# Gate weights on other engines, one step less in the mid scale, and new instruction orders

**Profile.** The page is one execution under the profiler, slowest core; times in us unless marked ns, Lnnn a source line. Parts: engine busy times, 40 slices in busy tenths (PEclk is TensorE's granted clock), DMA queues, the critical chain, the costliest instruction groups (busy, mean ns, idle before and its releaser), DMA issues.

```text
span 117.9 us, 2007 instructions; the slowest of 8 cores (115.7 to 117.9 us)
## 1 busy us (share of the span) xinstructions
PE 99.4 (84%) x638; PEld 71.0 (60%) x642; DVE 90.5 (77%) x237; ACT 93.4 (79%) x172; POOL 52.6 (45%) x92
## 2 busy tenths in 40 slices
PE   0829877999999998799999995878697999995990
PEld 0718756675748656468768651334454778974980
DVE  1562905865799999799789979997999979999231
ACT  0995087999999999868949868989999899963640
POOL 7809044000006276949846722871604695008600
PEclk9999999999999999999999999999999999999999
DMA  1988997200000000000000000000000000020222
GB/s 13 261 214 197 267 320 181 43 1 3 3 4 3 3 1 6 0 0 3 0 0 6 0 3 0 0 0 0 0 0 0 6 0 0 3 89 0 89 94 89
DMA packets 7186, 5.60 MB, mean 48 GB/s; under 512 B 2680, under 2 KB 6904, under 8 KB 7176
## 3 DMA queue, kind: packets, MB, share of 16 engines
q1 hardware_dynamic: 7072, 5.43, 17.0%
q10 hardware_dynamic: 104, 0.05, 0.4%
HBM read 4.39 MB, written 1.05 MB: 46 GB/s over the span
## 4 chain that ended last, share of the span: by engine, by line
DVE 28%; ACT 22%; PE 17%; DMA 12%; POOL 11%; issue 7%; SPq 1%; DVEq 0%; POOLq 0%; ACTq 0%
DMA ctx_rows<-in_ctx 12%; PE bank L531 5%; ACT decay L790 4%; DVE mx L1381 4%; POOL rs L1031 4%; ACT q_heads L739 4%; ACT tok L764 3%; DVE hid L1365 3%; ACT xn L795 3%; DVE cmat L1254 3%; PE hidden L496 2%; DVE hid L1374 2%; DVE mid L1313 2%; PE bank L463 2%; POOL off L1064 2%
## 5 line engine op out<-in xcount | busy, mean ns | idle before, releaser
L463 PEld LDWEIGHTS bank<-vals,cmat 128*128 128x128 f32 x128 | 15.3, 192 | 2.9 <-issue 2.4
L1030 POOL TENSOR_SCALAR ve<-mv 128x1 f32<-128x1 f32 (+2 forms) x14 | 3.5, 248 | 29.5 <-DVE mv L1298 27.9
L449 PE MATMUL score<-q_heads,qk 128*128 128x512 f32 x32 | 16.3, 606 | 0.4 <-DVE cmat L1254 0.3
L463 PE MATMUL bank<-vals,cmat 128*128 128x33 f32 x128 | 15.1, 273 | 0.1
L1084 POOL TENSOR_SCALAR tok<-tok,q 128x1024 f32<-128x1024 f32 x8 | 8.9, 1124 | 13.2 <-DVE q L1392 13.2
L739 ACT ACTIVATE q_heads<-qk 32x256 f32<-32x256 f32 x32 | 13.2, 411 | 0.4
L850 ACT ACTIVATE hq<-bank 128x512 f16<-128x512 f32 x16 | 9.1, 603 | 4.3 <-PE bank L531 4.3
L496 PE MATMUL hidden<-xt,w1t 128*128 128x512 f16 x44 | 11.0, 379 | 1.7 <-DVE hid L1374 1.4
L1031 POOL TENSOR_TENSOR rs<-ve,half_neg 128x1 f32<-128x1 f32 (+2 forms) x14 | 11.0, 789 | 1.2
L1254 DVE SCALAR_TENSOR_TENSOR cmat<-score,decay 128x512 f32<-128x512 f32 x16 | 10.5, 674 | 0.5 <-PE score L449 0.5
L531 PE MATMUL bank<-ident_f,tok 128*128 128x128 f32 x64 | 8.9, 274 | 1.2 <-POOL tok L1084 0.8
(11 more groups left out here) (156 smaller groups left out, 257.8 us busy)
## 6 DMA issues: line engine op xcount, KB each, us to landing
x_in<-in_x SPq DMA_DIRECT2D x2, 512.0 KB, 7.8
ctx_rows<-in_ctx SPq DMA_DIRECT2D x2, 512.0 KB, 10.8
hid<-in_w SPq DMA_DIRECT2D x1, 1024.0 KB, 16.6
hid<-in_w SPq DMA_DIRECT2D x2, 512.0 KB, 14.0
out<-mid SPq DMA_DIRECT2D x2, 256.0 KB, 2.8
out<-mid SPq DMA_DIRECT2D x4, 128.0 KB, 1.7
keys<-parts SPq DMA_DIRECT2D x18, 2.0 KB
ln_row<-in_ln_scale SPq DMA_DIRECT2D x1, 128.0 KB, 5.9
```

Source lines behind the costliest of these rows:

```text
L449: pe.matmul(b_score[:, c, :], qk[:, i, KC + c, :], q_heads[:, i % RING, c].rearrange("p r s -> p (r s)"), start=True, stop=True).then_inc( ...
L463: mm = pe.matmul(b_cell[:, CELL * h:CELL * (h + 1)], cmat[:, i % 2, h // HALF, h % HALF, :], vals[:, i, h, :], start=True, stop=True)
```

**Timings so far.**

| | before |
|---|---|
| time, median of 3 runs | 120.29 us (119.92 to 120.55) |
| the profiled execution's own time | 119.65 us |
| its span, slowest of 8 cores | 117.9 us (115.7 to 117.9) |
| VectorE busy | 90.5 us, 77% |
| ScalarE busy | 93.4 us, 79% |
| TensorE matmul busy | 99.4 us, 84% |
| GpSimd busy | 52.6 us, 45% |
| DMA busy, first eight of 40 slices | tenths 1 9 8 8 9 9 7 2 |

**Task.**

```python
# per sequence: x, ctx are 128 tokens x 256; 8 heads of 32
q, k, v = layernorm(x), ctx, ctx
ifg = concat([q, k, v])                               # 128 x 768
ig, fg = (ifg @ igate_w.T + igate_b).T, (ifg @ fgate_w.T + fgate_b).T
cs = cumsum(log_sigmoid(fg))
log_D = where(tril, cs[:, :, None] - cs[:, None, :] + ig[:, None, :], -inf)
m = max(log_D, -1)
C = (q_h @ k_h.T / sqrt(32)) * exp(log_D - m)
h = (C / (max(abs(C.sum(-1)), exp(-m)) + 1e-6)) @ v_h
x = x + layernorm(h) * ln_scale                       # "mid"
# feed-forward: both linear layers with rows quantised to 8 bits, weights to -1, 0, 1
h = bit_linear(layernorm(x), w1)                      # 256 -> 1024
h = silu(depthwise_conv1d(h, conv_w, width=3) + conv_b)
out = x + bit_linear(h, w2)                           # 1024 -> 256
```

**Patch.** The gate weights are summed on GpSimd and placed on ScalarE instead of on VectorE. The factor 1024 of the mid scale goes into the deviation (`rstd`'s `unit`), so `scale_mid` has two steps for three. The feed-forward helpers take a group (list of sequences) and a chunk; the two groups stay at 4 sequences. Output 5 goes to the shared bank of outputs 0 to 4. The lists of all engines except the DMA queue's get a new order: among other things the decays of sequences 3 to 7 stand ahead of most weight and mid work, the spreads of heads earlier, the weight sums later, and the first mean and deviation of x ahead of the copy of the values.

```diff
+        LATE = 6
+        out_bank = [b_cell[:, n % 2 * D:(n % 2 + 1) * D] for n in range(LATE)]
+        out_bank += [hid_bank[n % 2][:, 0:D] for n in range(LATE, B)]
+        FFN = ((0, 1, 2, 3), (4, 5, 6, 7))
...
+            def place_gate_weights():                 # ScalarE, was VectorE
+                act.wait_ge(gate_tr, 1)
+                act.wait_ge(cleared, 1)
+                for k in range(2):
+                    at = (k + 1) * GROWS - HEADS
+                    ins = act.activation(gate_wt[:, :, at:at + HEADS], ..., ACT.Copy)
+                ins.then_inc(gate_ev, 1)
...
+            def gate_weights():                       # GpSimd, was VectorE
+                pool.wait_ge(gate_in, 16 * N_GATE)
+                pool.tensor_copy(gate_qc[:, 0:D], gate_raw[:, 0:D])
+                pool.tensor_tensor(gate_qc[:, D:2 * D], gate_raw[:, D:2 * D], gate_raw[:, 2 * D:], ALU.add)...
-                step(rstd(mv3, ve3, rs3, 2 * p, 2))
+                step(rstd(mv3, ve3, rs3, 2 * p, 2, XSCALE))
...
             def scale_mid(p, k):
-                    dve.tensor_scalar(deq3[:, lo:hi], mx3[:, lo:hi], TINY, XSCALE / 127.0, ALU.max,
+                    dve.tensor_scalar(deq3[:, lo:hi], mx3[:, lo:hi], TINY * XSCALE, 1.0 / 127.0, ALU.max,
                                       ALU.mult).then_inc(mid_step, 1)
-                elif k == 1:
-                    dve.reciprocal(inv3[:, lo:hi], deq3[:, lo:hi]).then_inc(mid_step, 1)
                 else:
-                    dve.tensor_scalar(q3[:, lo:hi], inv3[:, lo:hi], XSCALE, None, ALU.mult).then_inc(scale3, 1)
+                    dve.reciprocal(q3[:, lo:hi], deq3[:, lo:hi]).then_inc(scale3, 1)
...
 # ScalarE's list, head
             copy_qk(2)
+            spread_heads(0)
             copy_qk(3)
-            spread_heads(0)
             copy_qk(4)
             copy_qk(5)
+            spread_heads(1)
             log_sigmoid(0)
             copy_qk(6)
-            spread_heads(1)
+            spread_heads(2)
             copy_qk(7)
-            sum_weights(0)
+            spread_heads(3)
             floor_of(0)
-            sum_weights(1)
+            log_sigmoid(1)
             decays(0, 0)
             decays(0, 1)
-            sum_weights(2)
-            log_sigmoid(1)
+            sum_weights(0)
             decays(1, 0)
             decays(1, 1)
...
 # ScalarE's list, middle (new order)
+            decays(3, 1)
+            decays(4, 0)
+            decays(4, 1)
+            decays(5, 0)
+            round_weights(0)
+            decays(5, 1)
+            decays(6, 0)
+            round_weights(1)
+            decays(6, 1)
             norm_mid(0)
             norm_mid(1)
+            decays(7, 0)
+            decays(7, 1)
             copy_weights(0, 0)
             copy_weights(0, 1)
+            load_silu()
+            quantise_mid(0)
...
 # GpSimd's list
+            gate_weights()
+            rstd_x(0)
             copy_vals(0)
-            rstd_x(0)
             copy_vals(1)
             rstd_x(1)
```

More of the change, by code:

```diff
@@ L190, in build_program @@
         gate_q = sem("gate_q")
+        cleared = sem("cleared")
         gate_tr = sem("gate_tr")
@@ L273, in build_program, with tokens, chunk, chunk_bank @@
         UNIT = ((True, 0), (True, 1), (False, 0), (False, 1), (True, 2), (True, 3), (False, 2), (False, 3))
-        POOL_RIGHT = (1, 3, 5, 9, 11, 13)
-        DVE_RIGHT = [n for n in range(GROUPS * HC) if n not in POOL_RIGHT]
+        FFN = ((0, 1, 2, 3), (4, 5, 6, 7))
+        POOL_CHUNKS = ((1, 3, 5), (1, 3, 5))
+        POOL_RIGHT = [HC * q + c for q in range(len(FFN)) for c in POOL_CHUNKS[q]]
+        DVE_RIGHT = [n for n in range(len(FFN) * HC) if n not in POOL_RIGHT]
+        TURNS = [(i, half) for seqs in FFN for half in range(2) for i in seqs]
+        MAXIMA = [(i // 2, half) for seqs in FFN for half in range(2) for i in seqs[::2]]
+        def tokens(q):
+            at = FFN[q][0] % SEQS * S
+            return FFN[q][0] // SEQS, slice(at, at + len(FFN[q]) * S)
+        def chunk(q, c):
+            g, at = tokens(q)
+            return hid[:, g, c, at]
+        def chunk_bank(q, c):
+            return hid_bank[(HC * q + c) % 3][:, 0:len(FFN[q]) * S]
+        def by_seq(ap):
+            return ap.rearrange("p (b s) -> p b s", s=S)
         POOL_QUANT = (0, 1, 2, 3, 4, 5, 6, 7)
@@ L495, in hidden, with turn_hidden @@
                 for k in range(2 * KC):
-                    mm = pe.matmul(hid_bank[n % 3], w1t[:, k % KC, c * P:(c + 1) * P], xt[:, g, k, :],
+                    mm = pe.matmul(chunk_bank(q, c), w1t[:, k % KC, c * P:(c + 1) * P], xt[:, g, k, at],
                                    start=k == 0, stop=k == 2 * KC - 1)
                 mm.then_inc(hid_psum, 1)
[L500 to L506, removed]
+            def turn_hidden(i, half):
+                t = TURNS.index((i, half))
+                q = next(k for k in range(len(FFN)) if i in FFN[k])
+                last = HC * q + HC // 2 * (half + 1)
+                if i == FFN[q][0]:
+                    pe.wait_ge(right_done, len([n for n in DVE_RIGHT if n < last]))
+                    pe.wait_ge(right_added, len([n for n in POOL_RIGHT if n < last]))
                 if t >= 2:
@@ L512, in turn_hidden @@
                     pe.wait_ge(cmat_ready, 2 * B)
+                at = i % SEQS * S
                 for k in range(HC // 2):
                     mm = pe.transpose(tok_bank[t % 2][:, k * P:(k + 1) * P],
-                                      hid[:, g, HC // 2 * half + k, i * S:(i + 1) * S], ident_f[:])
+                                      hid[:, i // SEQS, HC // 2 * half + k, at:at + S], ident_f[:])
                 mm.then_inc(tok_psum, 1)
@@ L542, in ffn_out @@
                     pe.wait_ge(result, n)
-                elif n > 4:
-                    pe.wait_ge(left_done, GROUPS * HC)
+                elif n >= LATE:
+                    pe.wait_ge(left_done, len(FFN) * HC)
                     pe.wait_ge(right_done, len(DVE_RIGHT))
+                first, second = n < LATE and n % 2 == 0, n < LATE and n % 2 == 1
                 for c in range(HC):
                     mm = pe.matmul(out_bank[n], hq[:, c, i * S:(i + 1) * S], w2t[:, c, :],
-                                   start=c == 0 and n not in (1, 3), stop=c == HC - 1 and n not in (0, 2))
+                                   start=c == 0 and not second, stop=c == HC - 1 and not first)
                 mm.then_inc(ffn_psum, 1)
@@ L559, in _ @@
             turn_qk(4)
+            gate(2)
             turn_qk(5)
-            gate(2)
             gate(3)
+            gate(4)
             turn_qk(6)
+            gate(5)
+            turn_qk(7)
+            gate(6)
             score(0, 0)
[L565 to L569, removed]
+            gate(7)
             exponents(0, 0)
             exponents(0, 1)
-            turn_floor(0)
-            gate(7)
+            score(0, 1)
@@ L574, in _ @@
             exponents(1, 0)
             exponents(1, 1)
+            score(1, 0)
+            score(1, 1)
             values(0)
             exponents(2, 0)
-            score(1, 0)
             exponents(2, 1)
-            total_weights()
-            score(1, 1)
+            turn_floor(0)
             score(2, 0)
             exponents(3, 0)
+            score(2, 1)
+            values(1)
+            score(3, 0)
+            score(3, 1)
             exponents(3, 1)
-            values(1)
-            score(2, 1)
@@ L587, in _ @@
-            score(3, 0)
             exponents(4, 0)
             values(2)
+            score(4, 0)
             exponents(4, 1)
-            score(3, 1)
-            score(4, 0)
-            turn_floor(1)
-            score(4, 1)
-            values(3)
+            total_weights()
+            exponents(5, 0)
+            values(3)
+            exponents(5, 1)
+            exponents(6, 0)
+            score(4, 1)
+            turn_floor(1)
+            score(5, 0)
+            exponents(6, 1)
@@ L596, in _ @@
+            exponents(7, 0)
+            values(4)
+            score(5, 1)
+            score(6, 0)
+            exponents(7, 1)
             turn_weights(0, 0)
             turn_weights(0, 1)
-            score(5, 0)
+            values(5)
             turn_weights(0, 2)
-            score(5, 1)
-            values(4)
             turn_weights(0, 3)
+            score(6, 1)
+            score(7, 0)
             turn_weights(1, 0)
-            exponents(5, 0)
-            exponents(5, 1)
             turn_weights(1, 1)
+            values(6)
@@ L624, in _ @@
[L624 to L628, removed]
-            turn_ffn_in(4)
+            stream(3)
+            hidden(0, 0)
+            hidden(0, 1)
+            hidden(0, 2)
+            turn_ffn_in(4)
+            stream(2)
+            hidden(0, 3)
+            turn_ffn_in(5)
+            hidden(0, 4)
+            hidden(0, 5)
             stream(1)
[L631 to L634, removed]
+            hidden(0, 6)
@@ L635, in _ @@
```

(333 more changed lines are left out.)

144 lines of the change are left out of this document (46 added, 98 removed).

**Predicted.** VectorE and ScalarE were taken to share the limit between 24 and 90 us. Head +0.3, mid scale -0.8, order -0.8 and tail 0 gave -1.3, so 119.0 us, 8 in 10 between 116.9 and 121.3.

**After the run.** New time over old: 1.0262, so slower.

The kernel with the change takes 122.70 us (median of 4 runs, 121.82 to 123.19) against 120.11 us before (119.59 to 120.55): a ratio of 1.0262, 95% interval 1.0208 to 1.0316. A ratio leaves out slow runs and is not the quotient of the two medians (here 1.0216). The kernel is slower by 2.6 us, where 119.0 us, some 1.1 us less than before, was forecast, and it lies above the range given. The profiled execution took 122.22 us.

The account below looks back on a forecast made before the run.

Parts of the forecast that it names:

- the tail: The feed-forward part at the end: its groups keep their size and nearly their order, so a change of 0 us.
- Decays 5 to 7 no longer wait behind weight copies and quantising, so attention ends earlier: Middle of the kernel, attention: these decays come sooner on ScalarE and attention ends earlier; no size of its own given.
- Another 0.8 us: Middle: of 4.3 us that VectorE idles in the two long stretches, the new order gives 0.8 us back.
- A step less in the mid scale: Middle, ScalarE's 2.8 us wait: one of three 0.47 us steps goes, four times; 1.9 us at most, about 0.8 gained.
- The head: Start of the kernel, up to the first decay: that decay comes 1.4 us later, near 28.0, losing only 0.3 us.
- The way to slower: Late first decay shifts everything; mid work behind decays starves TensorE before feed-forward: adds 1.2 us, 121.5 us; slower given 0.22.

**Why the prediction was wrong.**

The measured cause: TensorE's clock fell from 1.00 to 0.50 (2.4 to 1.2 GHz) at the hand-over from attention to the feed-forward part, near 69.5 us, and stayed there for nearly 7 us. With twelve products that wait for nothing put into TensorE's gaps there, the clock held and the changed kernel took 120.49 us in place of 122.70: 2.2 of the 2.6 us. With the warm-up products, which keep TensorE busy but wait for the last cell rows, moved behind the third chunk of hidden units as well, it took 119.66 us, equal to the kernel before within its interval. The same move without the clock held gave no measurable gain (123.05 us).

- "The feed-forward groups keep their size and nearly their order: 0." This is the step that failed: the tail was put at nothing. The work was the same, but the order on TensorE at the hand-over was not. Two of the first four turns (TensorE's transposes of the mid rows into the feed-forward input) had moved behind the last product with the values, and the warm-up had moved ahead of the first chunk. Between 68 and 72 us TensorE was busy 1.14 and 1.12 of each 2 us. The clock fell, the eight products of the first two chunks took 3.62 us in place of 1.89, and VectorE sat idle 2.64 us; the first row maxima of the feed-forward part and the last output step were 2.63 and 2.66 us later.
- "Decays 5 to 7 no longer wait behind weight copies and quantising, so attention ends earlier" failed in its second half. ScalarE had the last decay ready at 56.6 us, where it was 63.2 before, but VectorE, busy 5.90 of the 6 us from 60 to 66 in both kernels, took its last product of scores and decays at 66.63 us, before at 66.61. Earlier decays won nothing, and they pushed mid work back: their buffers hold two sequences, VectorE frees them, and ScalarE waited 2.27 us for it ahead of the last decay. These are ScalarE's last decay and the normalising of the second pair of mid rows, in the changed kernel:

```profile
56.03 0.60 ACT L830 ACTIVATE decay<-hidden 128x512 f32<-128x512 f32 x1 [2.27 <-DVE cmat L1287]
...
61.27 0.59 ACT L835 ACTIVATE xn<-mid,off,rs 128x256 f32<-128x256 f32 x1
```

  And in the kernel before:

```profile
58.01 1.15 ACT L795 ACTIVATE xn<-mid,off,rs 128x256 f32<-128x256 f32 x2
...
62.58 0.59 ACT L790 ACTIVATE decay<-hidden 128x512 f32<-128x512 f32 x1
```

  The second pair was normalised by 61.9 us, before by 59.2. As the rows read, this made the last turn late, and the turn ahead of it waited 0.86 us for copies that stood behind mid work on ScalarE; so the gaps opened. No run tested this step by itself.
- Another 0.8 us was to come back from the 4.3 us that VectorE idles between 36 and 60 and between 66 and 90 us. Its idle time there rose to 7.2 us (busy 21.23 and 19.60 of 24 us each), and with the loss at the hand-over removed the kernel only equalled the one before (119.66 us).
- A step less in the mid scale was to give 0.8 us. This term was mis-sized: alone it gave 120.09 against 120.00 us, ratio 0.9997 (0.9958 to 1.0037). ScalarE's wait that it shortens fell from 2.8 to 1.7 us, and the next wait of the chain rose from 0.9 to 1.6. The price of 0.47 us a step was also too high: it is the length of a step that stays, and the one that goes took 0.17 us beside it.
- The head went as said in kind: the first decay came 1.9 us later (1.4 forecast), and by 66.6 us nothing of it was left.
- The way to slower that the prediction named had two halves. The late first decay shifted nothing in the end. Mid work behind the decays that leaves TensorE short of input is what happened, but it was priced as a wait of 1.2 us. That wait is harmless: with the clock held and the warm-up out of the way the first chunk still started 2.9 us later than before (71.36 against 68.42), at no cost. The price was the clock.

The kernel before took 119.99 us beside the experiments, so 2.7 us have to be divided. Taking the clock first, they are 2.2 for the clock, 0.8 for the warm-up's wait once the clock is held (120.49 to 119.66), and for the remaining parts together -0.3 us (119.66 against 119.99), which the interval of their ratio (0.9947 to 1.0023) does not tell from nothing. The 0.8 is less sure than the 2.2: the intervals of the two ratios, 1.0022 to 1.0108 and 0.9947 to 1.0023, just touch. Not tried: making the input early in the changed kernel with nothing filled in, which would show whether the gaps vanish by order alone.

**What to carry to other kernels.**

Where one stage hands over to the next, read TensorE's own list and its gaps, not only the engines that are full: short gaps there nearly doubled the time of the products behind them (3.62 for 1.89 us), and as these fed the busiest engine, the kernel paid 2.2 us. Products meant to keep the clock up should wait for nothing later than the work they stand ahead of: moving four that do wait ahead of ready work cost the kernel before 4.0 us. And moving a stage's feed ahead on one engine ended nothing earlier here, as its consumer was full.

**What was not expected of the hardware.**

TensorE's clock fell without any long idle time. In the changed kernel it stood at 1.00 with 1.68 of 2 us busy, and fell in a stretch with 1.14 of 2 us busy, where the longest idle time ahead of a product is 0.86 us; just ahead of that idle time TensorE ran the sixteen products of 33 columns with the last values. The kernel before passes a stretch with only 0.60 of 2 us busy (72 to 74 us) at 1.00, between fuller ones, with a longer idle time in it:

```profile
73.44 1.02 PE L496 MATMUL hidden<-xt,w1t 128*128 128x512 f16 x4 [1.40 <-DVE hid L1374]
```

So the longest single idle time does not tell whether the clock falls. The two levels are 2.4 and 1.2 GHz: eight products of 512 columns took 1.89 and 3.62 us. The Trainium skill, page "TensorE: Matmul & The Clock Gate", Part 1, knows the same two levels and ties the lower one to recent idleness of the array; this trace agrees on the levels, and on the idleness as far as the clock held once the gaps were filled.

On all eight cores of the profiled executions the mean clock was 0.971 to 0.972 in the changed kernel and 0.998 or more before, so this is the program's doing and not one core's.
